# Shifted attention scores on 32 rows per head group, weight copies on another engine, and the second batch's routes turned at another place

**Profile.** How to read it: one execution, slowest core, us unless ns; L and a number is a source line. 1 busy time by engine, 2 the same in 40 slices (tenths; PEclk the granted TensorE clock), 3 DMA queues, 4 the chain that set the end, 5 groups by cost and what they waited for, 6 DMA issues and landing times.

```text
span 124.6 us, 1769 instructions
## 1 busy us (share of the span) xinstructions
PE 115.0 (92%) x529; PEld 86.4 (69%) x529; DVE 81.6 (65%) x218; ACT 73.5 (59%) x137; POOL 80.9 (65%) x89
## 2 busy tenths in 40 slices
PE   5998897799999999989889999997999999999990
PEld 1454676787986775856657788675777888878860
DVE  0679699948310998897584499984676376757520
ACT  4246895037779946945689946355565376564702
POOL 6765989964965796489675565554445686657620
PEclk9999999859999999999999999999999999999999
DMA  3999500000000000046620000000255665000002
GB/s 101 251 406 436 228 0 0 0 0 3 5 0 0 0 11 0 21 163 209 211 92 0 0 0 8 0 0 19 83 205 201 207 209 195 2 3 0 0 0 84
DMA packets 4889, 10.43 MB, mean 84 GB/s; under 512 B 848, under 2 KB 1104, under 8 KB 4752
## 3 DMA queue, kind: packets, MB, share of 16 engines
q1 hardware_dynamic: 4736, 10.20, 23.5%
q10 hardware_dynamic: 144, 0.13, 0.3%
HBM read 9.67 MB, written 0.66 MB: 83 GB/s over the span
## 4 chain that ended last, share of the span: by engine, by line
PE 67%; DVE 15%; ACT 9%; POOL 3%; issue 3%; DVEq 0%; ACTq 0%; POOLq 0%
PE bank L1018 17%; PE bank L1014 16%; PE bank L1015 15%; PE bank L1232 5%; PE bank L1101 3%; DVE w_hi L783 3%; PE bank L1023 2%; POOL q_lo L495 2%; ACT L550 2%; PE bank L1114 2%; PE bank L1211 2%; DVE q_lo L774 1%; PE bank L1046 1%; ACT yn L571 1%; ACT xn_hi L576 1%
## 5 line engine op out<-in xcount | busy, mean ns | idle before, releaser
L495 POOL TENSOR_TENSOR q_lo<-h,q_hi 128x512 fp32r<-128x512 f32 x31 | 40.3, 1307 | 26.7 <-ACT q_hi L624 26.5
L624 ACT ACTIVATE q_hi<-h 128x512 fp32r<-128x512 f32 x31 | 19.5, 629 | 21.1 <-PE bank L1018 16.6
L1014 PE MATMUL bank<-yn_hi,w_hi 128*128 128x512 f32 x68 | 28.0, 411 | 0.2 <-ACT act_g L608 0.2
L1018 PE MATMUL bank<-yn_lo,w_hi 128*128 128x512 f32 x68 | 27.0, 396 | 0.0
L1015 PE MATMUL bank<-yn_hi,w_lo 128*128 128x512 f32 x68 | 26.8, 394 | 0.0
L608 ACT ACTIVATE act_g<-bank 128x512 f32<-128x512 f32 x34 | 20.0, 592 | 5.3 <-POOL raw_w L490 2.7
L900 DVE TENSOR_TENSOR bank<-bank,act_g 128x512 f32<-128x512 f32 x20 | 14.0, 698 | 13.6 <-ACT act_g L608 8.5
L475 POOL TENSOR_TENSOR w_lo<-raw_w,w_hi 128x384 fp32r<-128x384 f32 x17 | 17.3, 1040 | 3.1 <-ACT w_hi L601 2.7
L1014 PEld LDWEIGHTS bank<-yn_hi,w_hi 128*128 128x128 f32 x68 | 12.8, 188 | 4.0 <-DVE h L916 0.7
L1018 PEld LDWEIGHTS bank<-yn_lo,w_hi 128*128 128x128 f32 x68 | 12.8, 188 | 3.1
L1015 PEld LDWEIGHTS bank<-yn_hi,w_lo 128*128 128x128 f32 x68 | 12.8, 188 | 2.5
(11 more groups left out here) (141 smaller groups left out, 178.6 us busy)
## 6 DMA issues: line engine op xcount, KB each, us to landing
routes<-route_rows_dram SPq DMA_DIRECT2D x40, 128.0 KB, 3.0
raw_w<-weights_dram SPq DMA_DIRECT2D x2, 576.0 KB, 7.2
raw_w<-weights_dram SPq DMA_DIRECT2D x1, 1152.0 KB, 11.8
raw_w<-weights_dram SPq DMA_DIRECT2D x1, 960.0 KB, 9.5
routes<-x_tok_dram SPq DMA_DIRECT2D x2, 256.0 KB, 3.7
small<-small_dram SPq DMA_DIRECT2D x1, 288.0 KB, 5.5
small<-small_dram SPq DMA_DIRECT2D x1, 257.0 KB, 3.1
out_t_dram<-att_t SPq DMA_DIRECT2D x1, 256.0 KB, 3.7
```

The costliest lines, as they stand in the source:

```text
L495: nc.gpsimd.tensor_tensor(h_lo[n % 2], product_of(n), h_hi[n % 2].bitcast(F32), ALU.subtract).then_inc(h_lo_ready, 1)
L624: nc.scalar.activation(h_hi[n % 2], product_of(n), ACT.Copy).then_inc(h_hi_ready, 1)
L1014: nc.tensor.matmul(out, lhs_t[0], rhs[0], start=start, stop=False)
L1018: return nc.tensor.matmul(out, lhs_t[0], rhs[1], start=False, stop=stop)
```

**Timings so far.**

| | us |
|---|---|
| median of 3 runs (lowest, highest) | 126.86 (126.07, 127.62) |
| the profiled execution, its own time | 126.29 |
| its span in the profile | 124.6 |
| TensorE busy | 115.0 (92%) |
| VectorE busy | 81.6 (65%) |
| GpSimd busy | 80.9 (65%) |
| ScalarE busy | 73.5 (59%) |

**Reference program.**

```python
# B=2, S=512, H=128, 16 heads of 8, 32 keys
xn = layernorm(x)
q = xn @ Wq + bq; k = ctx @ Wk + bk; v = ctx @ Wv + bv
y = x + softmax(q @ k.T / sqrt(8), per head) @ v @ Wo + bo
yn = layernorm(y)
scores = sigmoid(yn @ gate.T)          # 32 experts
combine = normalised top 6 of scores (in the top 4 of 8 groups, chosen with a bias) * 2.5
out = y + sum_e combine[:, e] * (silu(yn @ gate_e.T) * (yn @ up_e.T)) @ down_e.T
        + shared expert
```

**Modification.** The shifted scores of head group g contract only over its own 32 rows of query and key (`ROWS`), and so does the subtraction of the maxima, whose places in `smax` are spread to match. TensorE issues these matmuls term by term over the four groups instead of group by group, and the order of its list changes. Three of VectorE's five weight copies (pairs 3, 4, 5) are ScalarE's, and the two that stay are made before `xn_lo` of the second batch instead of after `gate_lo`. The second batch's second layer norm keeps its moments in PSUM. `route_high(1)` and `route_low(1)` come one unit sooner (17 instead of 18), and `rows(1)` comes behind the unit's other work on ScalarE. Two of the fill-in matmuls at the start are gone, and the keys of the second batch are masked before the values of the first.

```diff
-DVE_HIGH = (1, 2, 3, 4, 5)
+DVE_HIGH = (1, 2)
+ROWS = P // HG
...
-        mv2 = sb("mv2", [P, B * TPB, 2])
+        mv2 = sb("mv2", [P, TPB, 2])
...
-        xn_bank = [bank[0], bank[3]]
+        xn_bank = [bank[0], bank[0]]
...
-        smax_bank = [bank[0], bank[1]]
+        smax_bank = [bank[1], bank[1]]
...
+        def moments_of(b):
+            if b:
+                return bank[1][:, 0:2 * TPB].rearrange("p (t c) -> p t c", t=TPB)
+            return mv2[:]
...
-                                    pattern=[[-HPG, HG], [-1, HPG], [0, KEYS]],
+                                    pattern=[[-ROWS, HG], [-1, HPG], [0, KEYS]],
...
# GpSimd
             keys_low(0)
-            values(0)
             keys_high(1)
             keys_low(1)
+            values(0)
...
-            for pair in range(10):
+            for pair in range(8):
                 low_weights(pair)
...
-            for pair in range(10, 13):
+            for pair in range(8, 13):
                 low_weights(pair)
...
# ScalarE
             high_weights(0)
-            for g in range(HG - 1):
+            exps(0, 0)
+            query(1)
+            for g in range(1, HG):
                 exps(0, g)
-            query(1)
-            exps(0, HG - 1)
-            high_weights(6, 7, 8)
+            high_weights(3, 4, 5, 6, 7, 8)
...
             for n in range(STEADY, UNITS):
-                if n == 18:
+                if n == PAIRS + 1:
                     route_high(1)
-                    rows(1)
                 silu(n)
                 for m in weighted_at(n - 1):
                     if m not in RAW_DOWN:
                         high_part(m)
+                if n == PAIRS + 1:
+                    rows(1)
...
# VectorE
-                nc.vector.tensor_reduce(out=smax[:, b * TPB + t, 0:HEADS],
-                                        in_=bank[6 + t % 2][:].rearrange("p (h k) -> p h k", k=KEYS),
+                nc.vector.tensor_reduce(out=smax[:, b * TPB + t].rearrange("p (g r) -> p g r", g=HG)[:, :, 0:HPG],
+                                        in_=bank[6 + t % 2][:].rearrange("p (g h k) -> p g h k", g=HG, k=KEYS),
...
-                mark(moments(y, stats2, mv2, b, lo, hi))
+                mark(moments(y, stats2, moments_of(b), b, lo, hi))
...
+            query_low(0)
+            reciprocal_deviation(1)
             dve.wait_ge(kv_done, 2)
...
-            reciprocal_deviation(1)
-            query_low(0)
             for t in range(TPB):
                 score_max(0, t)
+            high_weights(*DVE_HIGH)
             low_of(row(xn_lo, 1), row(xn_hi, 1), xn_bank[1][:], xn_hi_ready[1], 1, xn_lo_ready[1])
...
-            high_weights(*DVE_HIGH)
             query_low(1)
...
-                if n == 18:
+                if n == PAIRS + 1:
                     route_low(1)
...
# TensorE
+            def rows_of(g):
+                return slice(g * ROWS, (g + 1) * ROWS)
+
+            def keys_for(tensor, b, g):
+                return tensor[rows_of(g), b, g * HPG:(g + 1) * HPG].rearrange("p h k -> p (h k)")
+
+            def query_for(tensor, b, g):
+                return tensor[rows_of(g), b * SEQ:(b + 1) * SEQ]
+
+            def shifted_high(b):
+                pe.wait_ge(kblk_lo_ready[b], 1)
+                if b == 0:
+                    pe.wait_ge(kv_read, 2)
+                    pe.wait_ge(q_lo_ready[0], 1)
                 else:
+                    pe.wait_ge(probs_ready[0], HG)
                     pe.wait_ge(smax_ready[1], 3)
-                high(shift_bank[b][g][:], keys_for(b, g), (row(q_hi, b), row(q_lo, b)))
...
+                for g in range(HG):
+                    nc.tensor.matmul(shift_bank[b][g][:], keys_for(kblk_hi, b, g), query_for(q_hi, b, g),
+                                     start=True, stop=False)
+                for g in range(HG):
+                    nc.tensor.matmul(shift_bank[b][g][:], keys_for(kblk_lo, b, g), query_for(q_hi, b, g),
+                                     start=False, stop=False)
+
+            def shifted_low(b):
+                pe.wait_ge(q_lo_ready[b], 1)
+                for g in range(HG):
+                    nc.tensor.matmul(shift_bank[b][g][:], keys_for(kblk_hi, b, g), query_for(q_lo, b, g),
+                                     start=False, stop=False)
+
+            def shift(b):
+                pe.wait_ge(neg_pick_set, 1)
+                pe.wait_ge(smax_t_ready[b], 1)
+                for g in range(HG):
+                    nc.tensor.matmul(shift_bank[b][g][:], neg_pick_r[rows_of(g), g], query_for(smax_t, b, g),
+                                     start=False, stop=True).then_inc(score_t_done[b], 1)
...
-            keep_warm(bank[4], 4)
+            keep_warm(bank[4], 2)
...
-            shifted_high(0, 0)
-            shifted_low(0, 0)
-            shifted_high(0, 1)
+            shifted_high(0)
+            shifted_low(0)
             scores(0, 2)
-            shifted_low(0, 1)
-            scores(0, 3)
-            shifted_high(0, 2)
-            shifted_low(0, 2)
+            pe.wait_ge(xn_lo_ready[0], 1)
             pe.wait_ge(xn_act_ready[1], TPB)
             turn(xn_bank[1], xn, 1, 0, 4).then_inc(xn_t_done[1], 1)
+            scores(0, 3)
             for t in range(TPB):
                 turn_max(0, t)
+            shift(0)
             query_high(1)
-            shift(0, 0)
-            shift(0, 1)
-            shift(0, 2)
             query_low(1)
             head_sums(0, 0, 0)
-            shifted_high(0, 3)
-            shifted_low(0, 3)
-            shift(0, 3)
+            scores(1, 0)
+            scores(1, 1)
             head_sums(0, 0, 1)
             head_sums(0, 0, 2)
...
             head_sums(0, 1, 3)
+            shifted_high(1)
+            shifted_low(1)
             turn_att(0, 0, 2)
...
             for t in range(TPB):
                 turn_max(1, t)
+            shift(1)
             project(0, 2, 4, 2)
-            shifted_high(1, 1)
-            shifted_low(1, 1)
-            shift(1, 0)
-            shift(1, 1)
-            shifted_high(1, 2)
-            shifted_low(1, 2)
-            shift(1, 2)
-            shifted_high(1, 3)
-            shifted_low(1, 3)
-            shift(1, 3)
```

More of the change, by code:

```diff
@@ L748, in moments @@
                 for t in range(lo, hi):
-                    last = nc.vector.bn_aggr(out[:, b * TPB + t], st[:, b * TPB + t])
+                    last = nc.vector.bn_aggr(out[:, t], st[:, b * TPB + t])
                 return last
@@ L812, in residual @@
                 dve.wait_ge(y_ready[b], count)
-                mark(moments(y, stats2, mv2, b, lo, hi))
+                mark(moments(y, stats2, moments_of(b), b, lo, hi))
                 settle()
                 v = slice(b * TPB + lo, b * TPB + hi)
-                nc.vector.tensor_scalar(var_eps[:, v], mv2[:, v, 1], EPS, 0.0, ALU.add,
+                nc.vector.tensor_scalar(var_eps[:, v], moments_of(b)[:, lo:hi, 1], EPS, 0.0, ALU.add,
                                         ALU.add).then_inc(var2_ready[b], 1)
@@ L822, in shift_again @@
                 dve.wait_ge(rstd2_ready[b], count)
-                nc.vector.scalar_tensor_tensor(nmr2[:, v], mv2[:, v, 0], -1.0, rstd2[:, v], ALU.mult,
+                nc.vector.scalar_tensor_tensor(nmr2[:, v], moments_of(b)[:, lo:hi, 0], -1.0, rstd2[:, v], ALU.mult,
                                                ALU.mult).then_inc(nmr2_ready[b], 1)
@@ L830, in normalise_again @@
                     i = b * TPB + t
-                    nc.vector.tensor_scalar(tile_of(yn, b, t), tile_of(y, b, t), mv2[:, i, 0:1], rstd2[:, i:i + 1],
+                    nc.vector.tensor_scalar(tile_of(yn, b, t), tile_of(y, b, t), mv2[:, t, 0:1], rstd2[:, i:i + 1],
                                             ALU.subtract, ALU.mult).then_inc(yn_ready[b], 1)
@@ L918, in _ @@
             dve.wait_ge(x_in[0], 16)
-            moments(x, stats, mv, 0).then_inc(var_ready[0], 1)
+            moments(x, stats, mv[:, 0:TPB], 0).then_inc(var_ready[0], 1)
             reciprocal_deviation(0)
@@ L929, in _ @@
             dve.wait_ge(x_in[1], 16)
-            moments(x, stats, mv, 1).then_inc(var_ready[1], 1)
+            moments(x, stats, mv[:, TPB:B * TPB], 1).then_inc(var_ready[1], 1)
+            query_low(0)
+            reciprocal_deviation(1)
             dve.wait_ge(kv_done, 2)
@@ L1028, in query_high @@
                 pe.wait_ge(xn_hi_ready[b], 1)
+                if b:
+                    pe.wait_ge(smax_t_ready[0], 1)
                 high(q_bank[b][:], (wq_hi[:], wq_lo[:]), (row(xn_hi, b), row(xn_lo, b)))
@@ L1049, in turn_max @@
             def turn_max(b, t):
-                if t == 0:
-                    pe.wait_ge(*((xn_lo_ready[0], 1) if b == 0 else (q_lo_ready[1], 1)))
+                if t == 0 and b:
+                    pe.wait_ge(q_lo_ready[1], 1)
                 pe.wait_ge(smax_ready[b], t + 1)
@@ L1055, in turn_max @@
                     last.then_inc(smax_t_done[b], 1)
[L1057 to L1064, removed]
```

(58 more changed lines are left out.)

**Predicted.** TensorE was taken as the limit, with one hole at 17 to 24.5 us that belongs to VectorE. Savings of 2.3 + 2.0 + 0.6 = 4.9 us led to 122.0 us, range 119.8 to 125.0 us.

**Outcome.** New time over old: 0.970, so faster.

| | before | changed |
|---|---|---|
| median, us (lowest, highest) | 127.24 (126.07, 127.68; 4 runs) | 123.16 (122.73, 131.16; 4 runs) |
| ratio, 95% interval | | 0.970 [0.962, 0.978] |
| an execution's span, us, at its mean granted clock | 124.6 at 0.986 | 121.4 at 0.972 |

The account below looks back on a forecast made before the run.

Parts of the forecast that it names:

- the four would run side by side, 5.5 us less work: Shifted scores on TensorE: four matmuls on different 32 rows run at once, 7.4 us becoming 1.9.
- only about 2 us of this work would count: Attention up to the first logits: layer-norm chain and exponentials set the pace, so about 2 of 5.5 us count.
- three weight copies less take 3 x 0.78 = 2.3 us off VectorE's path: VectorE ahead of the second batch's maxima: three of five copies, 0.78 us each, leave, saving 2.3 us.
- the copies would cost nothing on ScalarE: ScalarE in the hole's stretch: it makes a copy in 0.52 us and idles there, so no added time.
- 0.6 us for the routes: Second batch's routes: the earlier place removes most of TensorE's 0.6 us wait on them.
- the hole would shrink and with it the stretch at a low clock: TensorE, busy 5.90 of 7.50 us at 17 to 24.5 us: less idling, shorter low clock, perhaps a few tenths repaid.
- the forecast sum of 4.9 us: Whole kernel: 2.3 us from copies, 2.0 from scores and 0.6 from routes, kept to the end.

**Why the time was forecast within its range, and which terms were off.**

The kernel went from 127.24 to 123.16 us (ratio 0.970, interval 0.962 to 0.978); 122.0 was forecast, with a range of 119.8 to 125.0. The main cause of the gain is that four matmuls of the shifted scores, each on its own 32 of 128 rows, run side by side. Four of them take 0.23 to 0.31 us, where four on all rows take 0.94 to 1.00. With the 32-row slices alone undone the median is 127.58 us; at one mean granted clock (0.973) its span is 125.9 us, the kernel before has 125.7 and the changed one 121.4. This cause was foreseen. The sum it went into was off in two terms and left out a cost, and these nearly cancelled, so it is in part luck that the total came out well.

- **That the four would run side by side, 5.5 us less work: right.** Measured 8 x 0.7 = 5.6 us. The Trainium skill, "TensorE: Matmul & The Clock Gate", section "Packing small matmuls — row/col tiling", says that matmuls on different row groups of the array run concurrently, and gives 3.07 times for four with 32 rows and 512 columns. The trace agrees that they do, and shows somewhat more: 1.00 / 0.31 = 3.2 times for the first set and 0.94 / 0.23 = about 4 times once one set follows another.
- **That only about 2 us of this work would count, because the layer norms and the exponentials set the pace: the most mis-sized term.** It measured 4.5 us at equal clock. Those chains take their inputs out of TensorE's queue: with all rows the second batch's first scores start 2.3 us later and what follows is later too. A chain that the shortened work feeds moves with it.
- **That three weight copies less take 3 x 0.78 = 2.3 us off VectorE's path: too much.** The path gave 1.0 to 1.3 us: with TensorE's holes filled, the logits come 26.19 us after TensorE first turns a tile of the normalised input with the copies on ScalarE and 27.36 with them on VectorE. VectorE has 3.85 us of copies with all five and 1.22 us with two. But two small operations behind the two, gate_hi and gate_lo, run beside GpSimd's subtractions and take 0.91 and 0.93 us, where with the copies back they come earlier, with GpSimd idle, and take 0.17 and 0.19 us. That leaves 2.6 - 1.5 = 1.1 us. In the kernel before they were slow already (0.40 and 0.98 us), so of what the whole change takes off this path they cost only 0.5 us. That the copies would cost nothing on ScalarE was right: behind its six it still waits 2.87 us for TensorE.
- **0.6 us for the routes: right, a little small.** With them one unit later TensorE waits 0.67 us again, the span at a clock of 0.972 is 0.7 to 0.8 us longer, and the stretch from the routes' turn to the end is 1.0 us longer.
- **That the hole would shrink and with it the stretch at a low clock: wrong.** The hole did close, and the low clock did not shrink. Three of 14 executions of the kernel before reached a mean clock of 0.986, which is (1 - 0.986) x 124.6 = 1.7 us of full-speed time lost, and ten had about 0.97, or 3.4 us. Of nine executions of the changed one none was above 0.972 (3.4 us lost, in four), three had 0.958 (5.1 us) and two 0.894 (13.7 us). In its profile the granted clock fell from its level of 2.4 GHz to that of 1.2 GHz for most of 22 to 26 us and again at 32 to 39 us. TensorE had been busy 8.79 of 12 us from 5 to 17 us, where it had been 11.20 in the kernel before; with the 32-row slices undone it is 10.21.

Nor was a cost of the new order in the sum. The terms make 4.5 + 1.2 + 0.8 = 6.5 us, and the change is worth 4.3 at equal clock. With all rows the kernel is no shorter than the one before (125.9 against 125.7), though the copies and the routes were worth about 2 us in the changed one. So the rest of the change costs about 2 us by this difference, if the terms add. TensorE's new order, which issues all four groups together behind all their waits, is the likely place; it was not run by itself, nor were the two fill-in matmuls less and GpSimd's order, so this is not shown. Against the forecast sum of 4.9 us the scores gave 2.5 us more, the copies 1.1 less, the routes 0.2 more, and about 2.2 were lost in this remainder: 4.3 us.

The clock is also why the copies matter more than their path. With them alone back on VectorE the kernel took 130.1 us, all four executions at a clock of 0.933 or less; once matmuls of zeros filled TensorE's holes it took 123.3 us. The same page of the Trainium skill, in the section "What's actually happening", says that the clock depends on how busy TensorE has recently been. The runs agree as far as they go: with this attention unfilled, 7 of 13 executions lay at 0.958 or less, and of 8 filled with matmuls of zeros, four of them with the copies back, none did. What decides in a single execution stays open. The profile of the kernel with only the routes put back has no filling, TensorE busy 9.28 of 12 us, and no first low stretch. The second stretch began behind 32 matmuls of 36 columns, in the filled kernels with TensorE hardly idle, and filling the changed kernel did not remove it. In the profile of the kernel before the same matmuls ran at full clock, behind thirteen of 512 columns on all rows. What starts it was not isolated.

**What to carry to other kernels.**

Contractions over few rows that come in sets should be put on different groups of 32 rows and issued next to each other: here four cost about as much as one. Count most of such a saving (here 4.5 of 5.6 us) where the chains of the other engines start from what TensorE delivers, even if they look like the limit. Work taken from TensorE may cost it some of its clock: look at the clock of several executions, before and after, and judge a second change (here the copies) with the clock held equal. One trace with or without a low stretch proves little. Ask also what a new order costs: undoing one part at a time told what the parts are worth, and only the sum that did not close told that something else had cost about 2 us.

**What was not expected of the hardware.**

A cast of 128x384 on VectorE took 0.31 us while GpSimd was idle (two in 0.62 us, in the kernel with all rows), 0.61 in the changed kernel, where GpSimd's addition was still running at the start of the two, and 0.77 with GpSimd subtracting two SBUF tensors all along (five in 3.85 us); for casts and subtractions of 128x32 it was 0.17 and 0.19 us against 0.91 and 0.93. Here is the quiet case, VectorE in the kernel with all rows:

```profile
16.46 0.62 DVE L791 CAST w_hi<-raw_w 128x384 fp32r<-128x384 f32 x2
16.99 0.68 DVE L778 TENSOR_TENSOR xn_lo<-bank,xn_hi 128x512 fp32r<-128x512 f32 x1
17.59 0.17 DVE L949 CAST gate_hi<-small 128x32 fp32r<-128x32 f32 x1
17.80 0.19 DVE L950 TENSOR_TENSOR gate_lo<-small,gate_hi 128x32 fp32r<-128x32 f32 x1
```

xn_lo, which reads one operand from PSUM, takes 0.68 us here and 0.69 in the kernel before, beside GpSimd's addition of two SBUF tensors (14.94 to 16.03 us). The Trainium skill, "SBUF — State Buffer", section "Who interferes with whom", says that VectorE casts in a two-port mode and its instructions with two SBUF inputs contend with GpSimd for a shared port pair, and others do not. The traces agree. A small VectorE operation next to a stream of GpSimd work can thus cost as much as a large one: here 0.91 and 0.93 us, nearly as long as one of GpSimd's own instructions (0.98).

One kernel, unchanged, had executions with spans of 121.4, 122.3 and 129.3 us at granted clocks of 0.972, 0.958 and 0.894: a spread of 6% that goes with the clock. In the execution at 0.894 the lower level held from about 18 to 45 us. What puts an execution there was not found.
